# Eight-core feature-pair attention kernel: scores in threes, transposes in larger chunks, early exponentials one step later, opening, middle stage and tail reordered

## The diff under test

- Transposes: groups of steps 6 to 15 are turned in chunks of 3, 3 and 4, after units (4,1), (7,1) and (10,1), where they were pairs after (4,1), (6,1), (8,1), (9,1), (10,1).
- Scores of steps 0 to 8 are taken three at a time after (4,1), (7,1), (10,1); steps 11, 12, 13 together after (14,0). `fm` has four slots, not three.
- The EARLY exponentials on ScalarE move from unit (11,0) to unit (12,0); the sums of EARLY (`spread_sums(0)`) stay behind unit (12,1) on TensorE, and `take_sums` goes ahead of `fold` on VectorE. The MIDDLE exponentials move from (14,1) to (14,0); pool set 0 goes behind the scores after (14,0).
- Opening: one unit runs ahead of the second opening transpose; the transposes of the last field and of the first groups come later.
- Tail: the spread rows rotate over three groups of banks, not two; `take_sums(LATE)` comes ahead of the maximum of the last stage; two layer-1 matmuls come later and there are fewer dummy matmuls.

```diff
--- before.py
+++ after.py
@@ -31,6 +31,7 @@
 BANKF = 512
 X_GROUPS = 3
 SLOTS = 3
+FM_SLOTS = 4
 SCALE = 100.0
 
 OPENINGS = 2
@@ -39,8 +40,9 @@
 GROUP_COL = LAST_COL + 1
 IDX_COLS = GROUP_COL + STEPS
 
-CHUNKS = ((1,), (2,), (3,), (4, 5), (6, 7), (8, 9), (10, 11), (12, 13), (14, 15))
-CHUNK_AT = {0: ((1, 0), (3, 1)), 1: ((2, 2),), 2: ((3, 3),), 4: ((1, 4),), 6: ((1, 5),), 8: ((1, 6),), 9: ((1, 7),), 10: ((1, 8),)}
+CHUNKS = ((1,), (2,), (3,), (4, 5), (6, 7, 8), (9, 10, 11), (12, 13, 14, 15))
+LAST_TURNED_AT = (0, 2)
+CHUNK_AT = {0: ((2, 0),), 1: ((0, 1), (2, 2)), 2: ((3, 3),), 4: ((1, 4),), 7: ((1, 5),), 10: ((1, 6),)}
 
 
 
@@ -49,20 +51,20 @@
 EARLY, MIDDLE, LATE, LAST = range(len(STAGES))
 SUMMED = ((EARLY, EARLY), (MIDDLE, LATE), (LAST, LAST))
 GPB = 3
-GATES = {3: 1, 4: 3}
-GATES.update({g: 3 * g - 10 for g in range(5, STEPS + 1)})
+GATES = {3: 1, 4: 3, 5: 5, 6: 7, 7: 9, 8: 11}
+GATES.update({g: 3 * g - 10 for g in range(9, STEPS + 1)})
 LOADS_FROM_UNIT = 40
 LINES_CLEARED_AFTER, BAND_CLEARED_AFTER, PICK_MADE_AFTER = 8, 10, 12
 POOLED = STAGES[LATE][1]
 SETS = tuple((g, min(GPB, m1 - g)) for m0, m1 in (STAGES[EARLY], (STAGES[EARLY][1], POOLED)) for g in range(m0, m1, GPB))
 EARLY_SETS = sum(1 for of in SETS if of[0] < STAGES[EARLY][1])
-SET_AHEAD_OF_SCORES, SET_BEHIND_SCORES = {(14, 0): 0, (15, 0): 2}, {(14, 1): 1}
-SCORES_AT = {(2, 3): (0,), (4, 1): (1, 2), (6, 1): (3, 4), (8, 1): (5, 6), (10, 1): (7, 8), (12, 1): (9, 10),
-             (13, 1): (11,), (14, 0): (12, 13), (15, 0): (14,)}
+SET_AHEAD_OF_SCORES, SET_BEHIND_SCORES = {(15, 0): 2}, {(14, 0): 0, (14, 1): 1}
+SCORES_AT = {(4, 1): (0, 1, 2), (7, 1): (3, 4, 5), (10, 1): (6, 7, 8), (12, 1): (9, 10),
+             (14, 0): (11, 12, 13), (15, 0): (14,)}
 FULL = (15,)
 EARLY_MAX_AT, EARLY_FOLD_AT = 12, 13
-EXP_AT = {(11, 0): EARLY, (14, 1): MIDDLE, (15, 0): LATE}
-WARM_UPS = (10, 2, 0)
+EXP_AT = {(12, 0): EARLY, (14, 0): MIDDLE, (15, 0): LATE}
+WARM_UPS = (9, 2)
 BY_VECTOR = ((15, 1), (15, 2))
 
 H1, H2 = 512, 256
@@ -96,7 +98,7 @@
         e_t = sb("e_t", [P, ROWS, WIDE])
         inner = sb("inner", [P, SLOTS, SIDES, QUADS, HALF])
         rel = sb("rel", [P, SLOTS, DUOS, SIDES, SIDES, HALF])
-        fm = sb("fm", [P, SLOTS, DUOS, SIDES, HALF])
+        fm = sb("fm", [P, FM_SLOTS, DUOS, SIDES, HALF])
         params = sb("params", [P, PARAMS])
         attn_w_t = params[:, W_AT:GNN_AT]
         gnn_h = params[:, GNN_AT:BIAS_AT].rearrange("p (s c) -> p s c", s=SIDES)
@@ -240,16 +242,16 @@
 
         RELS_BY_SCALAR = UNITS * STEPS - 1
 
-        L1_GROUP, SPREAD_GROUPS = (UNITS * STEPS - 3) % X_GROUPS, ((UNITS * STEPS - 1) % X_GROUPS, (UNITS * STEPS - 2) % X_GROUPS)
+        L1_GROUP, SPREAD_GROUPS = (UNITS * STEPS - 3) % X_GROUPS, tuple((UNITS * STEPS - k) % X_GROUPS for k in (1, 2, 3))
 
         def spread_ps(r):
-            return x_ps[:, SPREAD_GROUPS[r % 2], :, :]
+            return x_ps[:, SPREAD_GROUPS[r % X_GROUPS], :, :]
 
         def l1_ps(c):
 
             return (x_ps[:, L1_GROUP, 0, 0:ROWS], x_ps[:, L1_GROUP, 1, 0:ROWS], m_ps[:, 0:ROWS], s_ps[:, 0:ROWS])[c]
 
-        l2_ps = spread_ps(0)[:, 0, 0:H2 // SIDES]
+        l2_ps = spread_ps(1)[:, 0, 0:H2 // SIDES]
         y_ps = m_ps[0:1, 0:ROWS]
 
         EXPS = (2, 4, 6, 7)
@@ -388,7 +390,7 @@
                     pe.wait_ge(fm_ready, DUOS * halved_through(n))
                     for a in range(DUOS):
                         for h in range(SIDES):
-                            mm = pe.matmul(strip(to, DUOS * h + a), diag[:, n, a, 0, :], fm[:, n % SLOTS, a, h, :],
+                            mm = pe.matmul(strip(to, DUOS * h + a), diag[:, n, a, 0, :], fm[:, n % FM_SLOTS, a, h, :],
                                            start=n == m0, stop=n == m1 - 1)
                 mm.then_inc(scores_done, 1)
 
@@ -452,8 +454,10 @@
                     pe.wait_ge(exp_done, EXPS[LAST])
                     pe.wait_ge(pick_ready, 1)
 
-                if k >= 2:
-                    pe.wait_ge(last_read, k - 1)
+                if k == 2:
+                    pe.wait_ge(pool_read, EARLY_SETS + 1)
+                if k >= X_GROUPS:
+                    pe.wait_ge(last_read, k - X_GROUPS + 1)
                 for h in range(SIDES):
                     s = DUOS * h + a
                     mm = pe.matmul(spread_ps(k)[:, h, 0:HALF], strip(pick, s)[:, s, j, :], strip(exps, s), start=True, stop=True)
@@ -466,15 +470,16 @@
 
             pe.wait_ge(ident_ready, 1)
 
-            for i, warm_ups in enumerate(WARM_UPS):
-                keep_warm(x_ps[:, 0, 0, :], warm_ups)
-                if i < OPENINGS:
-                    turn_opening(i)
+            keep_warm(x_ps[:, 0, 0, :], WARM_UPS[0])
+            turn_opening(0)
+            keep_warm(x_ps[:, 0, 0, :], WARM_UPS[1])
             pe.wait_ge(params_loaded, 16)
             for n in range(STEPS):
                 for u in range(UNITS):
                     unit(n, u)
                     if n == 0 and u == 0:
+                        turn_opening(1)
+                    if (n, u) == LAST_TURNED_AT:
                         turn_last()
                     for after, c in CHUNK_AT.get(n, ()):
                         if after == u:
@@ -501,18 +506,17 @@
             for k in range(QUADS):
                 spread_row(k)
                 if k == 1:
-                    keep_warm(x_ps[:, L1_GROUP, 1, :], 1)
-                    pe.wait_ge(pool_read, EARLY_SETS + 1)
-                    for c in range(SIDES):
-                        layer1(c, w1_gnn, gnn_t, True)
+                    keep_warm(s_ps, 1)
             pool_set(EARLY_SETS + 1)
             spread_sums(2)
 
-            pe.wait_ge(last_read, QUADS - 1)
-            keep_warm(l2_ps, 1)
+            pe.wait_ge(last_read, 2)
             for p in range(SIDES):
                 at = slice(ROWS * p, ROWS * (p + 1))
                 pe.matmul(l2_ps[at, :], ident[:, at], head[:, 0, :], start=True, stop=False)
+            pe.wait_ge(last_read, QUADS - 1)
+            for c in range(SIDES):
+                layer1(c, w1_gnn, gnn_t, True)
 
             pe.wait_ge(pool_read, len(SETS))
             layer1(2, w1_gnn, gnn_t, True)
@@ -603,10 +607,10 @@
             copy_opening(1)
             for n in range(STEPS):
                 for u in range(UNITS):
+                    if (n, u) == LAST_TURNED_AT:
+                        copy_last()
                     if (n, u) not in BY_VECTOR:
                         relu(n, u)
-                    if n == 0 and u == 0:
-                        copy_last()
                     for after, c in CHUNK_AT.get(n, ()):
                         if after == u and c > 0:
                             copy_chunk(c)
@@ -637,12 +641,12 @@
                     product(n, h, 0, QUADS)
 
             def add_parts(n, duos=range(DUOS)):
-                if n >= SLOTS:
-                    dve.wait_ge(scores_done, n - SLOTS + 1)
+                if n >= FM_SLOTS:
+                    dve.wait_ge(scores_done, n - FM_SLOTS + 1)
                 for a in duos:
                     c = DUOS * n + a
                     dve.wait_ge(rel_ready, UNITS * n + SIDES * (a + 1))
-                    dve.scalar_tensor_tensor(fm[:, n % SLOTS, a, :, :], rel[:, n % SLOTS, a, 1, :, :], turn_sign[:, c:c + 1],
+                    dve.scalar_tensor_tensor(fm[:, n % FM_SLOTS, a, :, :], rel[:, n % SLOTS, a, 1, :, :], turn_sign[:, c:c + 1],
                                              rel[:, n % SLOTS, a, 0, :, :], ALU.mult, ALU.add).then_inc(fm_ready, 1)
 
             def relu_last(u):
@@ -782,19 +786,19 @@
                 if n == EARLY_MAX_AT:
                     row_max(EARLY)
                 if n == EARLY_FOLD_AT:
-                    fold(EARLY)
                     dve.wait_ge(row_of_ready, 1)
                     take_sums(EARLY)
+                    fold(EARLY)
                 if n == SLOTS - 1:
                     dve.wait_ge(turn_sign_ready, 1)
                 add_parts(n - 2)
 
+            row_max(MIDDLE)
             pool_weigh(0)
-            row_max(MIDDLE)
             pool_sum(0)
+            fold(MIDDLE)
+            pool_weigh(1)
             add_parts(STAGES[LATE][0], (0,))
-            pool_weigh(1)
-            fold(MIDDLE)
             pool_sum(1)
             add_parts(STAGES[LATE][0], (1,))
             pool_weigh(2)
@@ -803,9 +807,9 @@
             relu_last(1)
             relu_last(2)
             fold(LATE)
+            take_sums(LATE)
             pool_sum(2)
             row_max(LAST)
-            take_sums(LATE)
             pool_weigh(EARLY_SETS)
             take_sums(LAST)
             pool_sum(EARLY_SETS)
```

## What the kernel has to compute

```python
e = stack([tbl_f[ids[:, f]] for f in range(33)], axis=1)        # 512 x 33 x 128
row, col = np.triu_indices(33, k=1)                             # 528 pairs
inner = e[:, row] * e[:, col]
fm = relu(einsum('bpd,ad->bpa', inner, attn_W) + attn_b)
scores = einsum('ba,bpa->bp', gnn_feature, fm)
attn = softmax(scores, axis=1)
attn_output = einsum('bp,bpd->bd', attn, inner) * 100.0
h = concatenate([gnn_feature, attn_output, gnn_feature], axis=1)
h = relu(h @ W_top1 + b_top1)
h = relu(h @ W_top2 + b_top2)
y = h @ W_top3
```

## Where the time went without the edit

| quantity | value |
|---|---|
| time, median of 3 runs | 98.92 us (98.69 to 101.17) |
| time of the profiled execution | 98.04 us |
| span of the profiled execution, slowest core | 95.9 us |
| TensorE (PE) busy | 90.0 us, 94% of the span |
| VectorE (DVE) busy | 81.1 us, 85% |
| ScalarE (ACT) busy | 58.7 us, 61% |
| GpSimd (POOL) busy | 38.7 us, 40% |
| unit matmuls (L354) | 512, 60.7 us busy |
| scores matmuls (L391) | 120, 8.6 us busy |
| transposes of gathered rows (L425) | 15, 3.6 us busy |
| chain that ended last | PE 82%, DVE 6%, DMA 5%, issue 2% |

### Profiler output for the unedited kernel

One profiled execution on the slowest core, in us unless ns is written; L12 is line 12 of the kernel. 1 busy time (PEld: TensorE's weight loads), 2 busy tenths in 40 slices (PEclk: granted clock), 3 DMA queues, 4 the chain that ended last, 5 costly groups with the idle time before them and its releaser, 6 DMA issues.

```text
span 95.9 us, 1994 instructions; the slowest of 8 cores (95.5 to 95.9 us)
## 1 busy us (share of the span) xinstructions
PE 90.0 (94%) x788; PEld 55.3 (58%) x788; DVE 81.1 (85%) x138; ACT 58.7 (61%) x99; POOL 38.7 (40%) x31
## 2 busy tenths in 40 slices
PE   3988899999999999999999999899999999989981
PEld 3974455646646655665556466556464755365770
DVE  0669899998999999999999998949996869698931
ACT  6002589896885884899498859966672882620020
POOL 2587748683699899896048000040000000000000
DMA  1210210102010001111100389433200030200000
GB/s 14 36 42 14 55 27 27 34 0 55 0 34 0 22 9 27 27 34 31 27 27 0 41 250 227 148 78 31 32 7 0 0 52 9 26 7 7 0 0 0
DMA packets 4328, 3.50 MB, mean 37 GB/s; under 512 B 2812, under 2 KB 3580, under 8 KB 4320
## 3 DMA queue, kind: packets, MB, share of 16 engines
q1 hardware_dynamic: 3712, 2.20, 10.9%
q0 software_dynamic: 608, 1.18, 5.1%
HBM read 3.01 MB, written 0.35 MB: 35 GB/s over the span
## 4 chain that ended last, share of the span: by engine, by line
PE 82%; DVE 6%; DMA 5%; issue 2%; POOL 1%; ACT 1%; DVEq 0%
PE banks L354 58%; PE banks L391 8%; PE banks L442 4%; PE banks L425 3%; DMA open_rows<-in_table,idx 3%; DVE inner L628 3%; DMA idx_in<-in_ids 2%; PE banks L459 2%; PE banks L494 2%; PE banks L385 1%; POOL open_rows L312 1%; PE banks L528 1%; PE banks L465 1%; ACT rel L579 1%; PE banks L404 1%
## 5 line engine op out<-in xcount | busy, mean ns | idle before, releaser
L354 PE MATMUL banks<-inner,params 128*64 128x264 f32 x512 | 60.7, 389 | 0.4 <-DVE inner L628 0.4
L579 ACT ACTIVATE rel<-banks,shift,size 128x528 f32<-128x528 f32 x60 | 47.1, 791 | 16.8 <-PE banks L354 13.3
L354 PEld LDWEIGHTS banks<-inner,params 128*64 128x64 f32 x512 | 35.5, 137 | 22.4 <-issue 2.7
L628 DVE TENSOR_TENSOR inner<-e_t 128x1056 f32<-128x1056 f32 (+1 forms) x36 | 39.1, 1128 | 0.8 <-ACT e_t L557 0.6
L312 POOL DMA_INDIRECT rows<-in_table,idx x16 | 27.5, 1720 | 12.2 <-ACT rel L579 10.3
L645 DVE SCALAR_TENSOR_TENSOR fm<-rel,turn_sign 128x528 f32<-128x528 f32 x30 | 23.3, 803 | 2.0 <-ACT rel L579 1.7
L391 PE MATMUL banks<-fm,diag 128*32 128x264 f32 x120 | 8.6, 393 | 0.1
L465 PE MATMUL banks<-ident 128*128 128x128 f32 x32 | 7.0, 382 | 1.5 <-POOL ident L307 1.5
L465 PEld LDWEIGHTS banks<-ident 128*128 128x128 f32 x32 | 6.2, 284 | 1.9 <-POOL ident L307 1.5
L337 POOL TENSOR_TENSOR w_gnn<-w 128x512 f32<-128x512 f32 x1 | 1.3, 1271 | 10.7 <-DMA head<-in_head_rows 10.7
L442 PEld LDWEIGHTS banks<-band,rows 128*128 128x128 f32 x30 | 3.7, 189 | 2.0 <-issue 2.0
(11 more groups left out here) (69 smaller groups left out, 48.1 us busy)
## 6 DMA issues: line engine op xcount, KB each, us to landing
w<-in_W_top SPq DMA_DIRECT2D x1, 768.0 KB, 6.7
w<-in_W_top SPq DMA_DIRECT2D x1, 512.0 KB, 7.5
rows<-in_table,idx POOLq DMA_INDIRECT x16, 3.1
band_scratch<-attn_lines SPq DMA_DIRECT2D x2, 110.2 KB
band<-band_scratch SPq DMA_DIRECT2D x4, 37.1 KB, 2.9
head<-in_head_rows SPq DMA_DIRECT2D x1, 128.0 KB, 9.2
band_scratch<-attn_lines SPq DMA_DIRECT2D x2, 61.2 KB
params<-in_attn_params SPq DMA_DIRECT2D x1, 98.0 KB, 2.9
```

The lines of the kernel that those rows point to most:

```text
L354: mm = pe.matmul(x_ps[HALF_P * j:HALF_P * (j + 1), at % X_GROUPS, h, 0:HALF], attn_w_t[:, HALF_P * p:HALF_P * (p + 1)], inner[:, n % SLOTS ...
L579: act.activation(rel[:, n % SLOTS, a, p, :, :], x_ps[:, at % X_GROUPS, :, 0:HALF], ACT.Relu, bias=shift[:, p, c:c + 1], scale=size[:, p, c ...
L628: dve.tensor_tensor(inner[:, n % SLOTS, h, q0:q0 + nq, :].rearrange("p q (i k) -> p q i k", k=HALF_HOPS), flat(e_t[:, :, :], at, [[ROWS * ...
```

## A guess before measuring

The prediction took TensorE to bound the kernel through the steps (94% busy), with VectorE close behind. Its terms, -0.8 -0.4 +0.5 +2.2 -0.6 = +0.9 us, were shaded down to 99.4 us, range 98.0 to 100.9.

## Measured

The kernel now needs 3.6% more time.

The changed kernel took 102.59 us (median of 4 runs, 101.89 to 103.68) against 99.0 us before (median of 4, 98.69 to 101.17): a ratio of 1.0356, 95% interval 1.0297 to 1.0416. It is slower by 3.6%.

What follows compares the result with a forecast made beforehand.

Steps and rivals of the forecast that it cites:

- The shading from the sum down to 99.4: Whole kernel: the +0.9 us sum was shaded down to 99.4 us, since VectorE may make up some of the middle.
- Late sums in the middle: Middle, after unit (12,0): later EARLY exponentials delay VectorE; TensorE waits 0.6 us for sums, then `fm` of step 13; +2.2 us.
- The stall put down to VectorE was ScalarE's: Before unit (12,0): the 0.42 us stall is ScalarE's exponentials holding back the relu; scores after (12,0) hide them, -0.4 us.
- Fewer changes between kinds of matmul: Up to unit (12,0): two stretches each of scores, transposes and units are removed, about 0.8 us saved.
- The opening: Opening: products of the second half wait for a transpose behind a whole unit, about 1 us later; 0.5 us reaches TensorE.
- The tail: Tail: the 0.38 us wait for sums goes and three groups of banks free the spread rows, about 0.6 us back.

## Afterwards

### Why the prediction missed: the schedule cost about what it summed, the lower clock three times as much

**Main cause.** The measured 102.59 us against 99.0 (ratio 1.0356, interval 1.0297 to 1.0416) is about 0.9 us of schedule (the order of the work) and some 2.7 us of lower TensorE clock. The granted clock is the share of its full speed that TensorE was allowed. In the profiled execution six of the eight cores ran at a granted clock of 0.81 from 69 us to the end, with spans of 99.0 to 99.8 us; the quicker of the two cores at full clock had 96.5 us, against 95.7 before. From 64.4 us, where a slowed core and a full one are level, to the last matmul it is 33.39 us against 30.08. With the full clock on every core of another chip the changed kernel took 99.88 us against 98.91, ratio 1.0093 (1.0049 to 1.0137).

**The step that failed.** The prediction of 99.4 us (98.0 to 100.9) summed durations at the full clock that the kernel before had on all cores of its profile, and put the clock at nothing: it had no term and no rival for it. Measured, the clock cost some 2.7 us. At full clock the sum comes out: +0.9 us said, 0.92 us by the ratio there (0.0093 times 98.91), with 0.5 to 1.4 us inside its interval. That it does so is in part luck. Its terms were -0.8 for fewer changes of matmul kind, -0.4 for a stall, +0.5 for the opening, +2.2 for the middle and -0.6 for the tail. The runs give about -0.9, -0.6, +1.2, +2.0 and -0.7: an opening sized at less than half is offset by the other four. The shading from the sum down to 99.4, for time that VectorE might make up, was not borne out either; the changed kernel took 99.88 us at full clock.

**What brought the clock down.** This is not settled. Three explanations were tried: the new waits of the middle stage, the denser batching, and the chip. With both the middle and the batching in it, the changed kernel had no core under 0.996 in ten executions on one chip. On two other chips one die was low under every kernel, the one before too (0.94 to 0.97 on the first of them). On the chip at full clock the batching alone and the changed kernel with its middle put back each had one execution in ten with a die at 0.83 to 0.89. So the change alone is not enough to bring a fall, and a low clock comes without its middle. But in the first measurement the kernel before had 0.998 or 1.0 on all cores in its profile, while all four executions of the changed one had at least five cores at 0.93 to 0.965. The clocks of the other executions of the kernel before are not recorded there. Three of its four took 98.69 to 99.07 us, though, and no recorded execution with a die near 0.95 took less than 100.76. That the changed kernel tips a chip near its limit is thus not excluded; no run showed it again. The 0.81 fits the peak-current limiter to 13/16 of the clock that the Trainium skill describes (page TensorE: Matmul & The Clock Gate, Part 1, section Seeing it yourself), 13/16 being 0.8125. Where that page says that the whole die is taken down, the trace differs: cores 0 and 1 stayed at 1.000 while 2 and 3 of the same die had 0.942 and 0.943.

**Late sums in the middle: right.** The prediction let later exponentials delay VectorE and so leave TensorE waiting. The exponentials of the first nine steps moved one step later on ScalarE, and everything behind them on VectorE followed. TensorE waited 0.62 us for the sums (about 0.6 said) and then 1.41 us for `fm` of step 13. The stretch from the end of unit (12,1) to the end of (14,1) went from 11.43 to 13.45 us, +2.0 where +2.2 was said. Moving these exponentials alone back to unit (11,0) brought the stretch to 11.74 us, but unit (12,0) 0.6 us later; the spans of cores at full clock went from about 96.6 to 95.6 us. So this one placement carries about 1 us of the middle's net 1.4 (2.0 lost here, 0.6 gained ahead of it).

**The stall put down to VectorE was ScalarE's: right.** Ahead of unit (12,0) the profile of before named the products of VectorE as releaser of a 0.42 us gap. The products were done at almost the same moment as the relu that frees the banks (near 61.0 and 60.9 us). With the middle of the change alone in the kernel before, the gap was gone and the stretch from unit (3,0) to (12,1) 0.63 us shorter, with 0.4 said. With the exponentials alone moved back in the changed kernel it returned, 0.42 us, with the relu named. With the larger batches alone, the exponentials in their old place, it was 0.41 us, and there too the relu was named.

**Fewer changes between kinds of matmul: right.** The larger transposed chunks and the scores in threes alone took 97.95 against 98.91 us, ratio 0.9909 (0.9856 to 0.9961). That is 0.9 us where 0.8 was said, and the median span of cores at full clock says the same (94.6 against 95.5 us).

**The opening: too small.** The prediction let 0.5 us of the later second opening transpose reach TensorE. It was about 1.2. From the first transpose to unit (3,0) the new opening takes 16.13 us. The old one takes 14.93 in the profile of before, less 0.59 us of scores that the batching moves away, and 14.43 in the profile of the batching alone, where the opening rows landed early. By the spans over all executions, the new opening and tail together add 0.5 us to the batching (95.1 against 94.6), with 0.7 us of gain in the tail. Where the 1.2 us come from is read from traces and not shown by a run. Two things are in it that I did not count: TensorE now waits for each half of the products in turn (0.31 us ahead of unit (1,0), for one), and the transpose of the first gathered group, which had run at 9.9 to 10.5 us as its rows landed, now stands behind unit (0,2), at 11.3 us.

**The tail: right.** It gave back 0.72 us (0.6 said): 14.10 to 13.38 us from unit (15,1) to the last matmul. The wait of 0.38 us for the sums went as said, but TensorE then waits 0.38 us for the last exponentials, so the gain comes from the rest of the tail; no run takes it apart.

### What to carry to other kernels

Before pricing a reordering, see which engine resumes from a moved event and follow it to the next place where TensorE waits: here the exponentials of one stage, moved one step later, held up VectorE, and TensorE stood still two steps on. A gap of under half a microsecond with two candidates that end together needs a run that moves one of them, since the profile names only the later.

When a kernel keeps TensorE busy on all eight cores, a sum of durations needs a second line for the clock: read the granted clock of every core first, and compare cores at equal clock, or the kernels on the same chip, before any difference is given to an edit. Check each term of a sum as well as its total: here the total at full clock came out with one term off by 0.7 us.

### What the runs showed of the hardware

- The granted clock has a level of 0.81 under load. A stretch of 24 unit matmuls without a gap took 2.89 us at 1.0 and 3.48 us at 0.81, 1.20 times as long where 1/0.81 is 1.23. From 64.4 us to the last matmul, with the waits in between and the fall at 69 us, 30.08 us became 33.39.
- It differs by chip and die, for the same kernel: all cores at 0.996 or more on one chip (96.3 to 97.8 us), four cores at 0.953 on another (99.9 us beside 96.7 us on the full die).
- It takes two shapes. In the first measurement there was one fall at 69 us, held to the end; in the run with the exponentials moved back there were dips, with full clock again between them and from 79 us on. The shape is not fixed by the kernel: on a third chip the changed kernel itself had dips between 25 and 70 us and full clock from there to the end.
- Cores of one die need not share it: 0 and 1 at 1.000, 2 and 3 at 0.942 and 0.943 in one execution.
